# The second half's statistics from rows in a first stage, and the building steps moved behind the sums of their item

**Profiler page.** How to read it: one execution, slowest core, us unless ns; L and a number is a source line. 1 busy time by engine, 2 the same in 40 slices (tenths; PEclk the granted TensorE clock), 3 DMA queues, 4 the chain that set the end, 5 groups by cost and what they waited for, 6 DMA issues and landing times.

```text
span 1686.2 us, 22898 instructions; the slowest of 8 cores (1672.2 to 1686.2 us)
## 1 busy us (share of the span) xinstructions
PE 1601.1 (95%) x7360; PEld 727.8 (43%) x7360; DVE 1010.4 (60%) x1027; ACT 698.7 (41%) x960; POOL 811.2 (48%) x446
## 2 busy tenths in 40 slices
PE   7879999999889899999988999999999999999997
PEld 3334544444334344444433445444444444444443
DVE  1783547676776958686847243646464646555555
ACT  3544343545234353535342223534344444444442
POOL 1694444445555647666644325343444444443431
PEclk9989999999999999999999999999999999999998
DMA  9101247846465554546459703323333333333331
GB/s 265 40 26 51 81 121 186 195 118 144 122 147 144 158 148 124 159 130 183 117 163 321 218 4 116 119 100 113 100 113 100 113 104 111 111 116 102 121 112 51
DMA packets 103446, 213.56 MB, mean 127 GB/s; under 512 B 10528, under 2 KB 43680, under 8 KB 101536
## 3 DMA queue, kind: packets, MB, share of 16 engines
q1 hardware_dynamic: 81584, 157.38, 31.4%
q10 hardware_dynamic: 19184, 46.32, 9.6%
q0 software_dynamic: 2560, 8.39, 2.6%
HBM read 176.40 MB, written 35.65 MB: 126 GB/s over the span
## 4 chain that ended last, share of the span: by engine, by line
PE 70%; DVE 9%; DMA 7%; issue 6%; POOL 3%; ACT 3%; ACTq 0%; DVEq 0%; SPq 0%; POOLq 0%
PE pb L715 58%; PE pb L664 7%; DMA pa<-xT 2%; POOL pa L1381 2%; PE pb L734 2%; PE pb L727 2%; DMA xs<-xd 1%; DMA xd<-pa 1%; POOL ring L1381 1%; DVE pa L1210 1%; DMA wf<-wu 1%; ACT pa L888 1%; DVE pa L1213 1%; DMA ring<-hgd 1%; ACT ring L1024 1%
## 5 line engine op out<-in xcount | busy, mean ns | idle before, releaser
L715 PE MATMUL pb<-xs,ring 128*128 128x512 f16 x6048 | 1338.0, 382 | 49.4 <-POOL ring L1381 23.6
L715 PEld LDWEIGHTS pb<-xs,ring 128*128 128x128 bf16 x6048 | 593.7, 98 | 776.7 <-issue 82.9
L1381 POOL TENSOR_TENSOR ring<-wf,ring 128x1024 bf16<-128x1024 f32 x244 | 561.6, 2307 | 702.8 <-ACT ring L1024 697.6
L1024 ACT ACTIVATE ring<-wf 128x1024 bf16<-128x1024 f32 x244 | 254.5, 1047 | 218.1 <-DVE wf L1190 77.7
L1054 DVE TENSOR_TENSOR ch<-ch,pb 128x512 f32<-128x512 f32 x96 | 65.7, 684 | 274.0 <-PE pb L715 206.3
L664 PE MATMUL pb<-ring,btb 128*128 128x512 bf16 x768 | 177.4, 381 | 0.6 <-DMA ring<-hgd 0.6
L821 ACT ACTIVATE ch<-pb 128x512 f32<-128x512 f32 x104 | 61.5, 591 | 251.3 <-PE pb L715 251.1
L664 PEld LDWEIGHTS pb<-ring,btb 128*128 128x128 bf16 x768 | 75.5, 98 | 92.0 <-issue 2.7
L1078 DVE TENSOR_TENSOR ch<-ch 128x512 f32<-128x512 f32 x64 | 68.1, 1064 | 50.3 <-ACT ch L848 44.5
L1381 POOL TENSOR_TENSOR pa<-pa 128x512 f16<-128x512 f32 x64 | 86.1, 1364 | 25.0 <-ACT pa L888 25.0
L1157 DVE TENSOR_TENSOR wf<-wf 128x1024 f32<-128x1024 f32 x34 | 62.4, 1834 | 38.4 <-POOL ring L1381 29.0
(11 more groups left out here) (116 smaller groups left out, 996.2 us busy)
## 6 DMA issues: line engine op xcount, KB each, us to landing
wf<-wu SPq DMA_DIRECT2D x142, 512.0 KB, 4.9
ring<-hgd ACTq DMA_DIRECT2D x64, 512.0 KB, 4.4
out<-ch SPq DMA_DIRECT2D x64, 256.0 KB, 3.2
ch<-xT SPq DMA_DIRECT2D x62, 256.0 KB, 6.6
xd<-pa SPq DMA_DIRECT2D x112, 128.0 KB, 3.3
xs<-xd SPq DMA_DIRECT2D x14, 1024.0 KB, 16.5
aux<-btu SPq DMA_DIRECT2D x32, 256.0 KB, 5.5
pa<-x ACTq DMA_DIRECT2D x32, 256.0 KB, 5.9
```

Of the source, the lines that this page charges most:

```text
L715: mm = tensor.matmul(bank[b][:], w[:, ks(kt)], xc(j, kt, lo_x), start=(start and kt == 0 and n == 0), stop=(stop and kt == 7 and n == 2), ...
L1024: scalar.activation(hilo(i)[0], wb[ROLE[c, u][SOURCE[name]]], AF.Copy).then_inc(act_w.up("hi", i), 1)
L1381: pool.tensor_tensor(dst, src, hi, ALU.subtract).then_inc(mark.up(*key_of), 1)
```

**Starting point.**

| | before |
|---|---|
| time, median of 3 runs | 1685.95 us (1685.45 to 1727.26) |
| the profiled execution: its time; its span | 1687.75 us; 1686.2 us (cores 1672.2 to 1686.2) |
| PE busy | 1601.1 us, 95% |
| VectorE busy | 1010.4 us, 60% |
| GpSimd busy | 811.2 us, 48% |
| ScalarE busy | 698.7 us, 41% |
| chain that ended last | PE 70%, DVE 9%, DMA 7%, issue 6% |

**Reference program.**

```python
xn = layernorm(x)                          # x: 8 x 2048 x 2048, over the last axis
r = sigmoid(xn @ Wa.T + ba);  i = sigmoid(xn @ Wx.T + bx)
a = exp(-8 * softplus(-Lam) * r)
u = sqrt(1 - a**2) * (i * xn)
h_t = a_t * h_(t-1) + u_t                  # a scan along the sequence
p = softmax(xn @ Wr.T + br)                # 8 experts of rank 64; the best one is taken
y = (B[e] @ (A[e] @ xn)) / 64 * p[e]
out = x + h + y
```

**Patch.** In the first stage the mean and variance of the second block of part 0 no longer come from TensorE: 4 MB of rows are loaded ahead of that block's columns, VectorE takes 16 `bn_stats` from them (eight, and one more, ahead of the first centring of block 0), and two groups of four small matmuls spread the means and scales over the partitions. GpSimd centres 8 tiles of block 1 instead of 5, and VectorE 8 instead of 11. The list of the first stage is ordered anew, with product 6 between the two groups of "made" tiles. Of the 32 later sums 18 go through other tiles and start earlier. The diagonals, building, and later sums of the rest move behind `post`; building starts earlier, takes 7 items per step in its first half and 6 in its second, and its landings are issued by ScalarE instead of GpSimd. At the end of part 0 the four first products of part 1 come after P4, in another order, and some reloads are issued later.

```diff
@@ -80,12 +80,11 @@
             out += [] if last else [(c, u + 1, "P1")]
             out += [(c, u, "H3")] if y else []
             out.append((c, u, "P3"))
-            out += [(1, -2, "P1")] if last and c == 0 else []
             out.append((c, u, "P4"))
             if not last:
                 out.append((c, u + 1, "P2"))
             elif c == 0:
-                out += [(1, -2, "P2"), (1, -1, "P1"), (1, -1, "P2")]
+                out += [(1, e, n) for n in ("P1", "P2") for e in EU]
     return out
 
 
@@ -117,13 +116,15 @@
 
 
 ROLE = roles()
+ROWS_E = 18
 GATED = [(0, 0), (0, 1), (1, 0), (1, 1), (0, 2), (0, 3), (1, 2), (1, 3)]
 SPLITS = ((0, (0, 4)), (3, (6,)), (0, (5, 3)), (2, (2, 1)))
 
 
 def extras():
 
-    before, after = {}, {}
+
+    before, after, late = {}, {}, {}
 
     def put(where, q, *step):
         where.setdefault(q, []).append(step)
@@ -139,40 +140,45 @@
             put(before, q + n, "gated", c, n)
         for hp in range(8):
             put(after, AT[c, 2 * hp, "P2"], "bt load", c, hp)
+    for n in range(ROWS_E):
+        put(before, 7 + n // 3, "later load", n)
+        put(after, 8 + n // 3, "later sum", n)
     q = AT[0, 1, "P1"]
-    for n in range(32):
-        put(before, q + n * 3 // 4 - 1, "later load", n)
-        put(after, q + n * 3 // 4 + 1, "later sum", n)
-    put(after, q + 25, "roots")
-    for hh, q in ((0, q + 26), (1, q + 77)):
-        put(after, q, "diagonals", hh)
+    for n in range(ROWS_E, 32):
+        m = (n - ROWS_E) * 3 // 4
+        put(before, q + m - 1, "later load", n)
+        put(late, q + m + 1, "later sum", n)
+    put(late, q + 12, "roots")
+    for hh, q, period in ((0, q + 13, 7), (1, q + 71, 6)):
+        put(late, q, "diagonals", hh)
         put(before, q + 2, "spread", hh, 0)
         put(before, q + 3, "spread", hh, 1)
-        put(before, q + 4, "land", 8 * hh)
+        put(late, q + 3, "land", 8 * hh)
         for kt in range(8):
-            r, s = q + 6 + 6 * kt, 8 * hh + kt
+            r, s = q + 5 + period * kt, 8 * hh + kt
             for k in range(4):
-                put(after, r + k, "build", s, k)
-            put(before, r + 2, "keep", s, 0)
-            put(before, r + 2, "keep", s, 1)
-            put(before, r + 4, "keep", s, 2)
-            put(before, r + 4, "keep", s, 3)
+                put(late, r + k, "build", s, k)
+            put(before, r + 3, "keep", s, 0)
+            put(before, r + 3, "keep", s, 1)
+            put(before, r + 5, "keep", s, 2)
+            put(before, r + 5, "keep", s, 3)
             if kt < 7:
-                put(after, r + 3, "land", s + 1)
+                put(late, r + 4, "land", s + 1)
     last = UNITS - 1
-    for name, parts in (("P1", ((0, 0),)), ("P2", ((4, 0),)), ("P6", ((1, 0), (1, 1))),
-                        ("P5", ((5, 0),)), ("H1", ((0, 1), (5, 1))), ("P7", ((2, 0), (2, 1))),
-                        ("H2", ((4, 1),)), ("P3", ((6, 0), (6, 1))), ("P4", ((3, 0), (3, 1)))):
+    for name, parts in (("P1", ((0, 0),)), ("P2", ((4, 0),)), ("P6", ((1, 0),)),
+                        ("P5", ((5, 0),)), ("H1", ((0, 1), (1, 1))), ("P7", ((2, 0),)),
+                        ("H2", ((4, 1), (5, 1))), ("H3", ((2, 1),)),
+                        ("P3", ((6, 0), (6, 1))), ("P4", ((3, 0), (3, 1)))):
         for j, h in parts:
             put(after, AT[0, last, name] + 1, "reload", j, h)
-    return before, after
+    return before, after, late
 
 
 def plan():
 
     steps = []
     add = steps.append
-    before, after = extras()
+    before, after, late = extras()
 
     def item(q):
         add(("fetch", q + LA))
@@ -182,11 +188,16 @@
         add(("prep", q + LA))
         steps.extend(after.get(q, ()))
         add(("post", q))
+        steps.extend(late.get(q, ()))
 
     add(("constants",))
-    for tb in range(2):
-        for n in range(XD):
-            add(("x load", tb, n))
+    for n in range(XD):
+        add(("x load", 0, n))
+    for i in range(4):
+        for h in range(2):
+            add(("row load", i, h))
+    for n in range(XD):
+        add(("x load", 1, n))
     for name in ("A11", "A12"):
         for u in EU:
             add(("load", 0, u, name))
@@ -194,30 +205,29 @@
         for name in ("A21", "A22"):
             add(("load", 0, u, name))
     for n in range(XD):
-        add(("mean", 0, n))
+        add(("mean", n))
     add(("mean out", 0))
+    done = 0
     for n in range(XD):
+        while done < 16 and (done < 8 or done < 9 + n):
+            add(("first stats", done))
+            done += 1
         add(("centre", 0, n))
-    add(("scale", 0))
-    for n in range(XD):
-        add(("mean", 1, n))
+        if n == 8:
+            add(("first means",))
+    add(("scale",))
+    add(("first scales",))
     for kt in range(8):
         add(("norm", 0, kt))
         add(("split", 0, kt))
-        if kt == 3:
-            add(("mean out", 1))
-    add(("prep", 0))
-    for n in range(XD):
-        add(("centre", 1, n))
-    add(("product", 0))
-    add(("prep", 1))
-    add(("product", 1))
+    for q in range(2):
+        add(("prep", q))
+        add(("product", q))
     for kt in range(8):
         add(("norm", 0, kt + 8))
         add(("split", 4, kt))
     for u in EU:
-        add(("first sums", u))
-    add(("scale", 1))
+        add(("first S1", u))
     add(("prep", 2))
     add(("product", 2))
     for kt in range(8):
@@ -231,31 +241,40 @@
             add(("prep", 4))
             add(("post", 1))
     add(("product", 3))
-    add(("post", 2))
     add(("product", 4))
     for kt in range(8):
+        add(("centre", 1, kt + 8))
         add(("norm", 1, kt + 8))
         add(("T2", kt))
         add(("split", 1, kt))
+        if kt == 1:
+            add(("post", 2))
         if kt == 2:
             add(("prep", 5))
+        if kt == 4:
             add(("post", 3))
-        if kt == 4:
-            add(("combine", 6))
-            add(("prep", 6))
     add(("product", 5))
     add(("post", 4))
-    add(("combine", 7))
+    add(("first S3", -2))
+    add(("combine", 6))
     for kt in range(8):
         add(("made", "T3", kt))
+        if kt == 2:
+            add(("prep", 6))
+    add(("first S3", -1))
+    add(("combine", 7))
+    add(("product", 6))
+    add(("post", 5))
+    add(("prep", 7))
+    for kt in range(8):
         add(("made", "X3", kt))
         add(("split", 6, kt))
         if kt == 1:
-            add(("prep", 7))
-        if kt == 4:
             add(("prep", 8))
-    add(("post", 5))
-    for q in range(6, NP):
+    add(("combine", 10))
+    add(("prep", 9))
+    add(("post", 6))
+    for q in range(7, NP):
         item(q)
     return steps
...
@@ -384,6 +404,9 @@
     SIGN = {1: sign16[:, 256:384], -1: sign16[:, 384:512]}
     MB, VB, TMPB = (4, 6), (5, 7), (4, 6, 5)
     MEAN = [half(ring[3][:].bitcast(F32), tb) for tb in range(2)]
+    ROWS = [xs[j][:].bitcast(F32)[:, 2048 * i:2048 * i + 2048] for j in (2, 6) for i in range(2)]
+    FIRST = [[xs[5][:].bitcast(F32)[:, 512 * w + 128 * i:512 * w + 128 * i + 128]
+              for i in range(4)] for w in range(2)]
     RB, GB = (4, 5), (6, 7)
     C_, SCB, YB = 3, 2, (4, 5, 6, 7)
     S1B, S2B, XSB = ch[0], ch[1], ch[13]
@@ -421,6 +444,10 @@
     all_means = bass.AP(pa, 0, [[2816, 128], [256, 2], [0, 2], [1, 256]])
     all_scales = bass.AP(bank[SCB], 0, [[512, 128], [256, 2], [0, 2], [1, 256]])
 
+    def later_tile(n):
+
+        return (ch[n % 6][:], n % 6) if n < ROWS_E else (T[(n - ROWS_E) % 5], (n - ROWS_E) % 5)
+
...
@@ -452,9 +479,16 @@
         by_dve = j in (2, 3) or (j == 6 and kt % 2)
         return act_x["hi", j, kt], (dve_x if by_dve else pool_x)["lo", j, kt]
 
+    def by_pool(tb, n):
+
+        return n < 8 if tb else n % 3 == 2
+
     def centred(tb, n):
-
-        return (pool_x if n % 3 == 2 else dve_x)["centred", tb, n]
+        return (pool_x if by_pool(tb, n) else dve_x)["centred", tb, n]
+
+    def first_built():
+
+        return split_of(0, 3, 7) + split_of(0, 6, 6) + split_of(0, 6, 7)
 
     def split_tile(j, kt):
...
@@ -586,6 +620,11 @@
                 tb, n = a
                 sync.dma_start(source(tb, n), xT[ks(n), tcols(0, tb)]).then_inc(
                     x_in[tb][n].up("x", by=16), 16)
+            elif k == "row load":
+                i, h = a
+                sync.dma_start(ROWS[i][:, 1024 * h:1024 * h + 1024],
+                               xin[512 + 128 * i:640 + 128 * i, 1024 * h:1024 * h + 1024]
+                               ).then_inc(row_in[2 * i + h].up("row", by=16), 16)
             elif k == "load":
                 load(*a)
...
+            elif k == "centre" and a[0] == 0:
+                n = a[1]
+                q.wait_ge(act_x["square", n])
+                tensor.matmul(bank[VB[0]][:], ones[:], T[n % 4], start=(n == 0),
                               stop=(n == XD - 1), skip_group_check=True).then_inc(
-                    pe_stat.up("square", tb, n), 1)
+                    pe_stat.up("square", n), 1)
```

(181 more changed lines are left out.)

3 lines of the change are left out of this document (1 added, 2 removed).

**Forecast.** TensorE was taken to bound the kernel, busy 1601.1 of 1686.2 us, with only its idle time and lower clock to win. Terms 16 + 4 + 4 + 4 = 28 us, rounded down to 26, gave 1660 us, range 1640 to 1684.

**Outcome.** Run time went down by 0.59%.

The kernel got 0.6% faster: 1678.28 us against 1689.06 us, ratio 0.9941 with a 95% interval of 0.992 to 0.9962. The forecast was 1660 us. The time lies within the range given, but the gain is less than half of the 26 us that the sum promised. Some executions of both kernels ran with some cores at a lower granted clock, so the ratio leaves these out (the medians of the others are 1686.45 and 1678.15 us, 8.3 apart), and four experiments on a chip where few were free of it (landings, building ahead, old order, early sums cut; the last three have ratios of 1.0022, 1.006 and 1.0011 to the kernel before, which are not used) are read from their undisturbed cores, at a mean granted clock of 0.97 or more.

A forecast was written before the change was run, and what follows sets the result against it.

The forecast's parts named there:

- waits for VectorE and GpSimd: Behind 300 us: TensorE waits 17.6 us for VectorE's sums and 14.4 for GpSimd's weight splits; half of 32.0, 16 us, won.
- clock: TensorE's lower clock that follows a long gap: 4 us won back as waits shrink.
- waits for reloads: End of part 0: moving the next part's first products behind P4 gives loads time, winning 4 of 8.2 us.
- first stage: Start of the kernel: 29.6 us of ones matmuls dropped, but only 4 us counted as won.
- 29.6 us of ones matmuls: First stage: 13.90 + 15.67 us dropped, mostly not won; first centring waits some 8 us for rows, then GpSimd takes over.
- the three additional centrings: First stage: GpSimd gets three more centrings at 1.24 us each, in work without a gap from 73 to 122 us.
- The 6.20 us gap: Near part 0's end: building ends about seven items earlier, so this gap and the 7.90 us of slowed matmuls should go.
- The way to the other side: Rows and later weights delay the first stage 8 us; ScalarE's waits for GpSimd delay weight casts, cancelling the adds' gain: about 1692 us.

The follow-up runs named there:

- landings: The changed kernel with the building's landings issued by GpSimd again instead of ScalarE; mean span 1663.8 us, 14.7 less than the kernel before on the same chip.
- building ahead: The changed kernel with later sums, diagonals, landings and building put ahead of their item's sums again; mean span 1671.8 us, 6.7 less than the kernel before, same chip.
- old order: The changed kernel with the earlier order of products and reloads at the end of part 0; mean span 1667.4 us, 11.1 less than the kernel before, same chip.
- early sums cut: The changed kernel with the 18 early later sums taken over 16 of 512 columns; mean span 1666.7 us, 11.8 less than the kernel before, same chip.

**Why the prediction was wrong.**

**The main cause.** The change takes away the waits that it acts on, but the moved work makes new waits in its new places, and the forecast had no term for them. Two were found. The landings (loads of x for the building of part 1's combinations), which ScalarE now issues, make late the fetches of the gated rows that the y products read. And 18 statistics, moved into the stage of the gates, make VectorE deliver the rows of that stage late. With the landings back on GpSimd and the 18 statistics cut to 16 of 512 columns, the kernel takes 0.9872 of the time before; as changed it takes 0.9949 on the same chip. That is 12.3 us between the two medians and 8.1 us between the mean spans (mean of the cores). The forecast's gain of 26 us exceeded the measured one, 1689.06 - 1678.28 = 10.8 us, by 15.2. Not all of the 12.3 us can be had, since cutting the statistics leaves out work that a complete kernel has to do somewhere. Singly, against the kernel before on the same chip, the landings put back take 14.7 us off the mean span and the statistics cut 11.8 us, where the change as it is takes off 10.4 to 10.9.

Term by term, as means over the eight cores in the profiled executions (us won):

| term | forecast | measured |
|---|---|---|
| waits for VectorE and GpSimd | 16 | 10.7 - 1.9 = 8.8 |
| clock | 4 | 0.7 |
| waits for reloads | 4 | 8.1 |
| first stage | 4 | 2.2 |
| new waits for fetches; longer waits for the building's diagonals | no term | -5.8; -1.1 |
| gates | no term | -4.0 |
| sum | 28 | 8.9 (the mean span fell by 9.0) |

**"I give back half of the 32 us of waits for VectorE and GpSimd, and 4 us of clock": the step that failed.** The part that depends on VectorE was right: its waits fell from 18.2 to 7.5 us on the mean core, and came back to 15.6 when the building was put ahead of the sums again. The part for GpSimd was not: its weight splits held TensorE for 10.1 us before and 12.0 after. And the sum put new waits at nothing. The landing now stands in ScalarE's list right ahead of a fetch of the gated rows, and waits there for GpSimd. On the slowest core one such fetch was issued 1.1 us behind the landing, took 13.6 us to land and held TensorE for 7.28 us. With the landing issued by GpSimd the same fetch went out 2.8 us earlier, landed in 3.8 us, before the landing was issued at all, and held nothing. On the mean core the fetches cost 6.1 us (0.3 before). They differ from core to core, and the slowest core counts: with the landings put back and the statistics cut, the time stands 7.6 us above the mean span, as changed 11.7 us. Spans and waits for fetches in the changed kernel (views of all cores, and of the waits of core 0, then core 3):

```profile
core 0: 1681.9 us, clock 0.972
core 3: 1660.9 us, clock 0.979
```

```profile
PE pb L703 <- DMA ring<-hgd: 11.6, 2, 7.3
```

```profile
PE pb L703 <- DMA ring<-hgd: 2.0, 1, 2.0
```

In this execution the slowest core has the longest of these waits and the fastest the shortest. Nor did the clock give back 4 us: TensorE's time outside its waits in the two stretches from the first y product to the router of part 1 went from 674.6 to 673.9 us. How large each new cost is by itself is less sure than their sum: with the landings alone moved back, part of the freed time returned as a wait of 8.0 us instead of 4.8 for the building's second diagonals.

The Trainium skill, in "DMA: Bandwidth & Descriptors", section "Issuing engines are not separate DMA queues", says that transfers run on the same 16 DMA engines and interleave, whichever engine started them. The trace agrees with it: with a landing under way a fetch took 7.5 us on the mean when both were in ScalarE's queue and 7.3 us when the landing was in GpSimd's, and 4.6 and 4.4 us without one. Its section "Queues, rings and completion order" says that each DMA engine serves its queues in turns, packet by packet; that a fetch gains by this when the landing is in another queue, no run here shows.

**Not seen at all: the gates.** The change moves 18 statistics of 0.69 us each, 12.4 us of VectorE, into the stage where the gates are worked. I gave that no price. The stage grew from 95.6 to 99.6 us. With these sums cut to 16 of 512 columns it took 96.7 us (and 96.0 with the landings put back as well, against 100.6 as changed), and TensorE's wait for the gates' rows on core 0 fell from 5.8 to 2.6 us. VectorE is 60% busy over the kernel, but here its few steps stand one behind the other on the path to TensorE's next matmul.

**"Most of the 29.6 us of ones matmuls isn't won; I count 4 us": nearly right.** The stage ends 2.2 us earlier, and TensorE's idle time in it rose from 25.3 to 46.6 us, which is where most of the matmuls' time went. As forecast, the rows ahead of the first centring (at 30.89 us instead of 24.01) and then GpSimd set its end: with the rows' statistics taken one by one beside the centring, GpSimd's splits started 2.96 us earlier and the stage ended 3.0 us earlier. Wrong was the part of the three additional centrings; in the changed kernel GpSimd still idles 4.88 us between its centring and the splits, so they cost nothing there. The splits as a whole took hardly longer, though their durations moved: eight of them took 9.42 us before and the same eight 12.57 us in the changed kernel, with VectorE normalizing and adding at the same time, but the eleven behind these took 16.43 us before and 13.74 after, together 25.85 and 26.31 us. GpSimd's timeline has, before and then after, the first four of the eleven:

```profile
87.37 6.31 POOL L1381 TENSOR_TENSOR xs<-ch,xs 128x512 f16<-128x512 f32 x4
```

```profile
89.12 4.95 POOL L1481 TENSOR_TENSOR xs<-ch,xs 128x512 f16<-128x512 f32 x4
```

The Trainium skill ("GPSIMD Engine Reference", section "Key points") says that GpSimd shares its SBUF interfaces with VectorE and that they contend when VectorE's instruction has two SBUF inputs. The durations agree with that; no run here isolates it.

**"The 6.20 us gap goes, and the new order gives 4 of the 8.2 us of reloads": right in the sum, not in the reason.** The stretch from unit 15 to the router of part 1 is 7.3 us shorter. But with the old order of products and reloads put back it took 88.3 us against 89.4: the order only exchanges 7.7 us of waits for reloads for 8 to 9 us of waits for weight splits. Their chain starts with a load of the residual x that takes 28.57 us among the reloads. And with the building's second half 7 items later the gap in unit 15 returned (4.94 us on one core) and the stretch took 98.5 us, while the stretch ahead became 8.5 us shorter; both together took 705.0 us instead of 704.4.

**What stays open.** From the first y product to the router of part 1 the changed kernel wins 715.2 - 704.4 = 10.8 us on the mean core, more than the 9.0 us by which the mean span fell: the first stage and the gates together lose 4.0 - 2.2 = 1.8. No part of the change alone explains these 10.8. Undone one at a time, the place behind the sums, the end's order and the earlier end of the second half each change the two stretches by 1.5 us or less in the profiled execution, as each exchanges one wait for another. Over all executions, and against the kernel before on the same chip, the mean span fell by 10.4 to 10.9 us as changed, by 6.7 us with the building ahead, by 11.1 us with the old order and by 7.3 us with the later second half; so the first and the last may carry 3 to 4 us each. The longer period of the first half, its earlier start and the removal of the 18 sums from this stretch were not tried alone. Nor is it explained why the landings and the cut statistics gain more together (8.1 us of mean span) than singly (about 4 and about 1).

**The way to the other side** named ScalarE's landings as the danger, since they wait in its list for GpSimd, by a delay of weight casts. The place and the wait in the list were right. The harm came to the fetch of the gated rows behind the landing, and no weight cast was needed for it. How its 1692 us is added up the forecast does not say.

**What to carry to other kernels.**

A wait that is taken away hands its time to the engine that comes second in the same place: before a gain is summed, ask what TensorE would meet next, and price what the moved work meets in its new place in the list. In a static list, an urgent transfer belongs ahead of one that can wait: here a fetch issued 1.1 us behind a landing took 13.6 us, and 3.8 us when it went first. That it helps to put the two into different queues was not shown. And where the metric is the slowest of eight cores, a wait that varies from 2 to 12 us between cores can cost more than its mean.

**What the runs showed of the hardware that was not expected.**

A fetch of 512 KB that was issued 1.1 us behind a landing of two times 256 KB took 13.6 us, and 3.8 us in the same place when it was issued ahead of the landing; with a landing of another queue under way one took 12.3 us, so a queue of its own did not protect it. Eight splits on GpSimd took 9.42 us before and 12.57 us beside a busier VectorE; a weight split of 128x1024 took between 2.1 and 3.2 us in the first stage of either kernel. TensorE stood idle from 51.5 to 58.1 and from 60.2 to 71.9 us, and the mean granted clock of the window from 40 to 80 us was 0.74, so part of it ran at 1.2 of the two levels of 1.2 and 2.4 GHz (0.96 before). From 80 to 120 us it was 0.87 and from 120 to 160 us 1.00 in both kernels, so the emptier first stage cost no clock behind it.
